# Position and bias table built by a TensorE product, its loads issued by ScalarE, and keys scaled in place in PSUM

### What is the reference?

```python
h = einsum('bnf,of->bno', patches, W) + b + pos_emb      # 1024 tokens x 256
h = h + attn(layernorm(h))    # 16 heads of 16, causal over 16 patches
h = h + ffn(layernorm(h))     # 4 experts, weighted by a gate

# in attn, for every head (EPS = 1.19e-07, scale = 1/4):
q_c = rms_norm(up_q(down_q(x)), q_norm_w)
k_c = rms_norm(up_k(down_kv(x)), k_norm_w)
q = concat(q_c, q_c @ W_QR.T);  k = concat(k_c, x @ W_KR.T)
scores = q @ k.T * scale
```

### Which lines change?

The position table and the bias come as 17 rows: a 0/1 table of 17 x 128 that selects the rows, and beside it the 16 position rows and the bias row of 256. One TensorE product after the first two patch products makes the 128 x 256 table in PSUM, and VectorE copies it to SBUF. ScalarE issues this load and that of the value weights ahead of its other work; the sync engine issued both before, behind the keep load. In the setup, VectorE scales the rotary key weights in PSUM before the mask instead of in SBUF after it, and makes the 16 combined norm weights `wqk` one step earlier. The normalised keys are written back to PSUM, and the product with `wqk` reads them there and writes SBUF. The other orders are the same.

```diff
 PE_ORDER = """
-patch.0.0-5 setup patch.1.0-1 setupv hnt.0 patch.1.2-5 proj.0 ...
+patch.0.0-1 position patch.0.2-5 setup patch.1.0-1 setupv hnt.0 patch.1.2-5 proj.0 ...
 # sync engine
             sp.dma_start(keep_sb[:, 0:late], keep[:, 0:late]).then_inc(ld_keep, 16)
-            sp.dma_start(value_columns(0, VALUE_W), value).then_inc(ld_value, 16)
-            sp.dma_start(first_columns(0, 2 * D), first).then_inc(ld_first, 16)
             load_x(1)
 # TensorE
+            def position():
+                pe.wait_ge(ld_first, 16)
+                mm(bank[5][:, 0:D], first_columns(0, P), first_columns(P, P + D), True, True).then_inc(position_done, 1)
 # ScalarE
+            act.dma_start(first_columns(0, P + D), first).then_inc(ld_first, 16)
+            act.dma_start(value_columns(0, VALUE_W), value).then_inc(ld_value, 16)
             act.wait_ge(ld_keep, 16)
 # VectorE
             def setup_position():
-                dve.wait_ge(ld_first, 16)
-                link(dve.tensor_tensor(pos[:, :], first_columns(0, D), first_columns(D, 2 * D), ALU.add))
+                dve.wait_ge(position_done, 1)
+                link(dve.tensor_copy(pos[:, :], bank[5][:, 0:D]))
             def setup_values():
...
+                dve.scalar_tensor_tensor(wqk[:, :], kp("wq"), HD * SCALE, kp("wk"), ALU.mult, ALU.mult)
             def setup_weights():
                 dve.wait_ge(setup_pe, 2)
-                link(dve.tensor_tensor(wbd[...], bank[6][...], kp("block")..., ALU.mult))
-                kr = wbd[:, 2, :].rearrange("p (h d) -> p h d", h=HC)
+                kr = bank[6][:, 2 * P:3 * P].rearrange("p (h d) -> p h d", h=HC)
                 link(dve.scalar_tensor_tensor(kr, kr, HD ** 0.5 * SCALE, all_heads(kp("wq")), ALU.mult, ALU.mult))
-                dve.scalar_tensor_tensor(wqk[:, :], kp("wq"), HD * SCALE, kp("wk"), ALU.mult, ALU.mult).then_inc(setup_done, 1)
+                dve.tensor_tensor(wbd[...], bank[6][...], kp("block")..., ALU.mult).then_inc(setup_done, 1)
 # norm_qk
-                dve.tensor_tensor(kn, ps[:, :, 1], rb[:, :, 1], ALU.mult).then_inc(kn_ready, 1)
+                dve.tensor_tensor(ps[:, :, 1], ps[:, :, 1], rb[:, :, 1], ALU.mult).then_inc(kn_ready, 1)
                 dve.tensor_tensor(qn, ps[:, :, 0], rb[:, :, 0], ALU.mult)
                 dve.wait_ge(kn_ready, g + 1)
-                k = heads(kbuf[:, gg, :])
-                dve.tensor_tensor(k, k, wqk[...], ALU.mult).then_inc(qk_ready, 1)
+                dve.tensor_tensor(kn, ps[:, :, 1], wqk[...], ALU.mult).then_inc(qk_ready, 1)
```

More of the change, by code:

```diff
@@ L62 @@
 PE_ORDER = """
[L63 to L77, removed]
@@ L78 @@
-down.8.4 up.9.4 down.8.5 up.9.5 down.8.6 up.9.6 down.8.7 up.9.7 down.9.0-7
+patch.0.0-1 position patch.0.2-5 setup patch.1.0-1 setupv hnt.0 patch.1.2-5 proj.0 patch.2.0-5 patch.3.0 hnt.1
+patch.3.1-2 proj.1 patch.3.3 keys.0 patch.3.4-5 patch.4.0-3 scores.0 patch.4.4 keys.1 patch.4.5 patch.5.0-2 scores.1
+patch.5.3 probs.0 hnt.2-3 patch.5.4-5 context.0 patch.6.0 probs.1 patch.6.1-3 context.1 patch.6.4-5 patch.7.0-4
+x2t.0 patch.7.5 x2t.1 proj.2-3 up.0.0-3 keys.2 up.0.4-5 keys.3 scores.2 up.0.6-7 down.0.0 scores.3 up.1.0 down.0.1
@@ new lines @@
+up.1.1 down.0.2 probs.2-3 hnt.4-5 up.1.2 down.0.3 context.2-3 up.1.3 down.0.4 up.1.4 down.0.5 up.1.5 down.0.6 up.1.6
+down.0.7 x2t.2-3 up.1.7 down.1.0 proj.4 up.2.0 down.1.1 up.2.1 down.1.2 up.2.2 down.1.3 proj.5 up.2.3 down.1.4
+keys.4 up.2.4 down.1.5 up.2.5 hnt.6 down.1.6 up.2.6 down.1.7 keys.5 up.2.7 down.2.0 up.3.0 hnt.7 scores.4-5 down.2.1
+up.3.1 probs.4 down.2.2 up.3.2 probs.5 down.2.3 up.3.3 down.2.4 up.3.4 down.2.5 context.4-5 up.3.5 down.2.6 up.3.6
+down.2.7 up.3.7 down.3.0 x2t.4 up.4.0 down.3.1 up.4.1 down.3.2 x2t.5 up.4.2 down.3.3 proj.6 up.4.3 down.3.4 proj.7
@@ new lines @@
+up.4.4 down.3.5 up.4.5 down.3.6 keys.6 up.4.6 down.3.7 up.4.7 keys.7 down.4.0 up.5.0 down.4.1 scores.6-7 up.5.1
+down.4.2 up.5.2 probs.6-7 down.4.3 up.5.3 context.6-7 down.4.4 up.5.4 down.4.5 up.5.5 down.4.6 x2t.6-7 up.5.6
+down.4.7 up.5.7 down.5.0 up.6.0 down.5.1 up.6.1 down.5.2 up.6.2 down.5.3 up.6.3 down.5.4 up.6.4 down.5.5 up.6.5
+down.5.6 up.6.6 down.5.7 up.6.7 down.6.0 up.7.0 down.6.1 up.7.1 down.6.2 up.7.2 down.6.3 up.7.3 down.6.4 up.7.4
+down.6.5 up.7.5 down.6.6 up.7.6 down.6.7 up.7.7 down.7.0 up.8.0 down.7.1 up.8.1 down.7.2 up.8.2 down.7.3 up.8.3
@@ L79 @@
+down.7.4 up.8.4 down.7.5 up.8.5 down.7.6 up.8.6 down.7.7 up.8.7 down.8.0 up.9.0 down.8.1 up.9.1 down.8.2 up.9.2
+down.8.3 up.9.3 down.8.4 up.9.4 down.8.5 up.9.5 down.8.6 up.9.6 down.8.7 up.9.7 down.9.0-7
 """
@@ L202, in first_columns @@
         def first_columns(a, b):
-            return hid[:, 1, a:b]
+            return hid[0:T + 1, 1, a:b]
         def all_heads(ap):
@@ L245, in build @@
             sem("zero_done"), sem("mask_ready")
+        position_done = sem("position_done")
         patch_done, hnt_done, proj_done, qkt_done = sem("patch_done"), sem("hnt_done"), sem("proj_done"), sem("qkt_done")
@@ L573, in _ @@
                     patch(*at)
+                elif kind == "position":
+                    position()
                 elif kind == "setup":
@@ L809, in setup_values @@
                 dve.tensor_copy(u_sb, bank[7][:, 0:2 * P].rearrange("p (a b) -> p a b", a=2)).then_inc(setup_u, 1)
+                dve.scalar_tensor_tensor(wqk[:, :], kp("wq"), HD * SCALE, kp("wk"), ALU.mult, ALU.mult)
             def setup_weights():
                 dve.wait_ge(setup_pe, 2)
-                link(dve.tensor_tensor(wbd[:, :, :].rearrange("p n (h d) -> p n h d", h=HC),
-                                       bank[6][:, :].rearrange("p (n h d) -> p n h d", n=4, h=HC),
-                                       kp("block").unsqueeze(1).unsqueeze(3).to_broadcast([P, 4, HC, HD]), ALU.mult))
-                kr = wbd[:, 2, :].rearrange("p (h d) -> p h d", h=HC)
+                kr = bank[6][:, 2 * P:3 * P].rearrange("p (h d) -> p h d", h=HC)
                 link(dve.scalar_tensor_tensor(kr, kr, HD ** 0.5 * SCALE, all_heads(kp("wq")), ALU.mult, ALU.mult))
-                dve.scalar_tensor_tensor(wqk[:, :], kp("wq"), HD * SCALE, kp("wk"), ALU.mult, ALU.mult).then_inc(setup_done, 1)
+                dve.tensor_tensor(wbd[:, :, :].rearrange("p n (h d) -> p n h d", h=HC),
+                                  bank[6][:, :].rearrange("p (n h d) -> p n h d", n=4, h=HC),
+                                  kp("block").unsqueeze(1).unsqueeze(3).to_broadcast([P, 4, HC, HD]),
+                                  ALU.mult).then_inc(setup_done, 1)
             def residual(g):
@@ L862, in norm_qk @@
                 ps = main_bank(g).rearrange("p (c a h d) -> p c a h d", c=NC_, a=2, d=HD)
-                dve.tensor_tensor(kn, ps[:, :, 1], rb[:, :, 1], ALU.mult).then_inc(kn_ready, 1)
+                dve.tensor_tensor(ps[:, :, 1], ps[:, :, 1], rb[:, :, 1], ALU.mult).then_inc(kn_ready, 1)
                 dve.tensor_tensor(qn, ps[:, :, 0], rb[:, :, 0], ALU.mult)
                 dve.wait_ge(kn_ready, g + 1)
-                k = heads(kbuf[:, gg, :])
-                dve.tensor_tensor(k, k, wqk[:, :].unsqueeze(1).to_broadcast([P, H, HD]), ALU.mult).then_inc(qk_ready, 1)
+                dve.tensor_tensor(kn, ps[:, :, 1], wqk[:, :].unsqueeze(1).unsqueeze(1).to_broadcast([P, NC_, HC, HD]),
+                                  ALU.mult).then_inc(qk_ready, 1)
             def keys(g):
@@ L1072 @@
     keep[:, KEEP["power"][0]] = -0.5
-    first = np.ascontiguousarray(np.concatenate([np.tile(a["L0_tok_pos_emb"].reshape(T, D), (GI, 1)), rows(a["L0_tok_b"])], axis=1), f32)
+    chosen = np.concatenate([np.arange(T)[:, None] == np.arange(P)[None] % T, np.ones((1, P))]).astype(f32)
+    first = np.ascontiguousarray(np.concatenate([chosen, np.concatenate([a["L0_tok_pos_emb"].reshape(T, D), a["L0_tok_b"].reshape(1, D)])], axis=1), f32)
     put(keep, KEEP, "wq", rows(at["q_norm_w"]))
```

### What does the profiler show before the change?

The page is one execution under the profiler, slowest core; times in us unless marked ns, Lnnn a source line. Parts: engine busy times, 40 slices in busy tenths (PEclk is TensorE's granted clock), DMA queues, the critical chain, the costliest instruction groups (busy, mean ns, idle before and its releaser), DMA issues.

```text
span 247.6 us, 5042 instructions
## 1 busy us (share of the span) xinstructions
PE 241.5 (98%) x1926; PEld 213.8 (86%) x1926; DVE 174.4 (70%) x392; ACT 148.1 (60%) x291; POOL 76.0 (31%) x81
## 2 busy tenths in 40 slices
PE   8999997999999999999999999999999999999995
PEld 7788786999999999888898999988888888888875
DVE  0589989987898749998647799952428844922732
ACT  2475846987689767788974544446445555754400
POOL 3289378011100455821301000009106960800000
DMA  7997725500022140653510000002201450000011
GB/s 240 365 358 242 253 86 144 114 3 3 0 21 25 27 147 6 174 108 97 140 35 0 4 0 0 3 1 87 83 3 42 133 163 3 0 0 0 3 36 50
DMA packets 26664, 19.80 MB, mean 80 GB/s; under 512 B 13824, under 2 KB 22288, under 8 KB 26640
## 3 DMA queue, kind: packets, MB, share of 16 engines
q1 hardware_dynamic: 26640, 19.48, 26.7%
HBM read 17.64 MB, written 1.05 MB: 75 GB/s over the span
## 4 chain that ended last, share of the span: by engine, by line
PE 93%; DVE 2%; DMA 2%; ACT 1%; SPq 1%; issue 1%; DVEq 0%
PE psum L404 89%; DMA keep_sb<-keep 2%; DVE acc L983 1%; PE psum L471 1%; PE psum L496 1%; PE psum L467 1%; PE psum L514 1%; PE psum L445 1%; DVE acc L981 1%; SPq L372 1%; DVE hid_l L953 1%; ACT L615 1%; ACT hid L705 0%; ACT hid L689 0%; ACT hid_h L688 0%
## 5 line engine op out<-in xcount | busy, mean ns | idle before, releaser
L404 PE MATMUL psum<-w2b,hid_h 128*128 128x256 f32 (+1 forms) x392 | 94.8, 319 | 0.2 <-DVE hid_l L953 0.2
L953 DVE TENSOR_TENSOR hid_l<-hid,hid_h 128x512 fp32r<-128x512 f32 (+1 forms) x80 | 57.4, 732 | 39.5 <-ACT hid L689 39.4
L688 ACT ACTIVATE hid_h<-psum,keep_sb 128x512 fp32r<-128x512 f32 (+1 forms) x80 | 48.1, 601 | 57.4 <-PE psum L404 54.3
L404 PEld LDWEIGHTS psum<-w2b,hid_h 128*128 128x128 f32 x392 | 66.1, 190 | 7.8 <-DVE hid_l L953 0.5
L404 PE MATMUL psum<-w2b,hid_l 128*128 128x256 f32 x256 | 72.0, 281 | 0.0
L404 PE MATMUL psum<-x2t_h,w1h 128*128 128x512 f32 (+1 forms) x160 | 57.8, 361 | 1.6 <-ACT hid L689 1.6
L404 PE MATMUL psum<-x2t_l,w1h 128*128 128x512 f32 (+1 forms) x160 | 56.0, 350 | 0.0
L404 PE MATMUL psum<-x2t_h,w1l 128*128 128x512 f32 (+1 forms) x160 | 55.5, 347 | 0.0
L404 PEld LDWEIGHTS psum<-w2b,hid_l 128*128 128x128 f32 x256 | 48.6, 190 | 1.0
L689 ACT ACTIVATE hid<-psum,keep_sb 128x512 f32<-128x512 f32 (+1 forms) x80 | 47.8, 598 | 0.0
L769 POOL TENSOR_TENSOR w1l<-raw,w1h 128x512 fp32r<-128x512 f32 x17 | 22.8, 1341 | 53.3 <-ACT w1h L676 52.1
(11 more groups left out here) (95 smaller groups left out, 263.4 us busy)
## 6 DMA issues: line engine op xcount, KB each, us to landing
raw<-w SPq DMA_DIRECT2D x48, 256.0 KB, 2.9
xt<-x_t SPq DMA_DIRECT2D x6, 384.0 KB, 4.6
out<-acc SPq DMA_DIRECT2D x8, 128.0 KB, 2.1
head_sb<-head_t SPq DMA_DIRECT2D x2, 384.0 KB, 3.5
vs<-vt SPq DMA_DIRECT2D x24, 32.0 KB, 2.2
b_sb<-b_rows SPq DMA_DIRECT2D x1, 512.0 KB, 5.6
head_sb<-head_t SPq DMA_DIRECT2D x2, 192.0 KB, 4.0
head_sb<-x_t SPq DMA_DIRECT2D x1, 384.0 KB, 7.0
```

What stands on the lines that cost most here:

```text
L404: return pe.matmul(o, a, b, start=first, stop=last, skip_group_check=not group)
L688: act.activation(hid_h[:, fc, 0:width], ps, ACT.Relu, bias=b1)
L953: dve.tensor_tensor(hid_l[:, fc, 0:width], hid[:, k % HR, 0:width], hid_h[:, fc, 0:width].bitcast(F32), ALU.subtract).then_inc(hidl_ready, 1)
```

### What were the times without the change?

| | |
|---|---|
| time, median of 2 runs | 249.84 us (249.75 to 249.93) |
| profiled execution | 249.38 us, span 247.6 us |
| TensorE matmul (PE) | 241.5 us busy, 98% of the span |
| VectorE (DVE) | 174.4 us, 70% |
| ScalarE (ACT) | 148.1 us, 60% |
| GpSimd (POOL) | 76.0 us, 31% |
| granted TensorE clock | 1.00 of full speed |
| chain that ended last | PE 93%, DVE 2%, DMA 2% |

### What happened to the run time?

The kernel now needs 1.2% more time.

The changed kernel took 254.12 us (median of 11 runs, 250.97 to 257.92) against 249.76 us before (10 runs, 249.34 to 252.65). The ratio is 1.0119 with a 95% interval of 1.0069 to 1.0169: slower by 1.2%, or 3.0 us, clear of noise. The ratio leaves out executions over 1.5% above the fastest of their kernel, so it is smaller than the quotient of the medians (4.4 us), and the profile shown here, of an execution of 256.04 us, is one that it leaves out.

The account below looks back on a forecast made before the run. The prediction took TensorE to bound the kernel where the change acts. Its terms summed to -0.2 to +0.5 us, most likely +0.1 us, giving 249.9 us, with 249.3 to 250.7 us as the range.

Parts of the forecast that it names:

- Two loads beside the head and keep loads would cost about 0.1 us by sharing the DMA engines, and TensorE waits for none of the loads.: DMA loads: sharing the engines could delay the keep load by some 0.1 us; TensorE does not wait for later loads.
- The product is priced by rows at full rate and swallowed by the idle stretch before the setup products.: Among first patch products: added fp32 product, about 0.43 us to the next start, swallowed by idling: +0.0 to +0.4 us.
- VectorE's savings buy nothing, and what VectorE does in PSUM costs nothing.: Setup on VectorE: weight product moved and key scaling left in PSUM should buy nothing; no TensorE wait hangs on them.
- Slower if ScalarE issued the load behind its 1.28 us table load.: At ScalarE's start: position load landing near 6.3 us, setup near 8.5 instead of 7.45 us, time about 250.9 us.

### Why was the prediction wrong?

The prediction was 249.9 us, within 249.3 to 250.7 us, and the kernel took 254.12 us: within 2% of the time before, but outside the range. The main cause is the shape of one small load. The positions and the bias come as 17 rows, which go one behind the other through one of the sixteen DMA engines. The first piece of patches and weights, which is spread over all sixteen, is then complete 0.90 us later (4.93 against 4.03 us), TensorE falls idle for 0.99 us behind its warm-up products, and then works at its lower clock level, 634 instead of 379 ns for a patch pass. With the load padded to 32 rows and nothing else different, the kernel took 250.12 us against 250.01 us for the old one run beside it, and the pass took 379 ns. With the 17-row load alone added to the old kernel, it took 252.36 us, and the pass 634 ns: about half of the loss of 4.4 us by medians is this load's alone, and the rest came with the added product.

- *Two loads beside the head and keep loads would cost about 0.1 us by sharing the DMA engines, and TensorE waits for none of the loads.* This is the step that failed: it priced the bytes, not the shape, and looked at the keep load, not at the first piece. In the trace one packet that reports a finished part stands for the 17 rows, against sixteen for a 16-row load; the sixteenth part of the first piece came 0.58 us behind the fifteenth (0.06 us before, 0.02 us with 32 rows), and TensorE could start at 4.97 instead of 4.08 us.
- *The product is priced by rows at full rate and swallowed by the idle stretch before the setup products.* Both held roughly where the clock was full: with 32 rows the next patch pass started 0.63 us behind the product's start, where 0.43 us was forecast, the idle stretch before the setup products was gone, and the whole change cost 0.1 us by medians (0.6 us between the profiled executions). They did not hold at the lower level, where the next patch pass started 1.15 us behind the product's start. The sum had no term for the rate. Eleven warm-up products in place of six, with the loads as late as in the change, took the median from 254.12 to 251.29 us.
- *How the loss divides.* All the loads of the change without the product: 251.76 us against 249.68 us, so 2.1 us. The product behind the six patch products: 252.68 us, 0.9 us more, and each execution with it took longer than each one without it. The product where the change put it, behind the first two: 254.12 us. That last step of 1.4 us is not clear of the spread: the ratios to the kernel before are 1.0107 and 1.0119, and their intervals overlap almost wholly. In the profiles the full rate is there near 10 us where the product is absent or behind the patches, and at 16.85 us where it stands among them; but the latter profile is of one of the longest executions, and whether the place of the product delays the rise is not shown.
- *VectorE's savings buy nothing, and what VectorE does in PSUM costs nothing.* Right. That part alone took 249.76 us against 250.01 us, and TensorE had no new wait. The product of the keys with the norm weights went from a mean of 460 to 415 ns on VectorE, none of it on the way to the end.
- *Slower if ScalarE issued the load behind its 1.28 us table load.* This was the wrong way to be slower: ScalarE issued it first, at 0.73 us, and the table load came at 1.65 us. That issue put the load beside the first piece; no run issued it later, so what a later one would cost stays open.

The Trainium skill, "TensorE: Matmul & The Clock Gate", section "What's actually happening", says that the lower level is the default and that activity releases it. The traces agree in part: the warm-up passes run at the lower level in every trace (a median of 421 ns, with six products and with eleven), and the higher one comes later. Why it comes when it does is open. Passes of 634 ns follow the idle stretches of 0.8 to 1.1 us, and passes of 379 ns those of 0.10 and 0.35 us, which makes the idle stretch the likely link between the late piece and the lost rate. But with VectorE's part alone three passes at the lower level followed 0.14 us of idle time, and with eleven warm-up products the lower level held to 7.2 us with no idle time at all.

### What carries over to other kernels?

Before moving a small load to another queue or another time, count its rows: if it lands on few DMA engines, price it by that engine's packets one behind the other (here 17, most of 65 ns, so some 1.1 us), and ask which large load in flight waits for this engine. Where a kernel warms TensorE up ahead of its first data, the landing of the first piece can count twice, as a wait and in the clock level of what follows; give a load that may delay it a shape that spreads, as the 32 rows did here, or try it behind that piece, which no run here did. And work inserted into the first products costs its price at the rate that holds there, which the durations in the trace tell, also where the clock has no record.

### What did the runs show of the hardware that was not expected?

- A load of 17 rows of 1.5 KB, 25.5 KB in all, added alone to the kernel before, delayed the first patch pass by 1.0 us (5.08 against 4.08 us); one of 32 rows and 48 KB in the changed kernel, by 0.25 us (4.33 us).
- Behind 2.93 us of warm-up products and an idle stretch of 0.8 to 1.1 us, TensorE stayed at the lower level until 9.4 to 10.5 us in three profiles and until 16.85 us in the changed kernel's. The granted clock of 1.00 ahead of that time stands for no record.
- Eleven warm-up products ran at the lower level throughout: 22 passes in 5.07 us, 421 ns median, and the rise came at 7.2 us. In the kernel before, the full rate was there at 4.08 us, after 2.93 us of warm-up. So the rise does not come at a fixed place in the program, and executions of one kernel differ: the changed one ranged over 7 us, from 250.97 to 257.92 us.
